# Decoder layer: the cross attention's outputs from fp32 products to three fp32r terms

### Which function is being tuned?

```python
V = einsum('bshd,hde->bshe', vh, Wh)                    # 2 heads of 128
scores = einsum('bshe,bthe->bhst', Q, K) / sqrt(hd)
masked = scores * Dn[None]                              # decay
A = maximum(abs(masked.sum(axis=0)), 1.0)               # sum over the whole batch
O = einsum('hst,bthe->bshe', A, V).reshape(b, s, dim)
Y = (O - mu) / sqrt(var + GN_EPS) * gn_gamma + gn_beta
W = relu(x @ wg_w)
return W * Y @ wo_w
...
```

### What does the change do?

`cross_out` runs six products per chunk with fp32r operands in place of two with fp32 operands. `aT` becomes a pair: VectorE writes the high part, then the low part. The values become pairs (`v_pair`), kept in buffers that are free by then, and in three new ones (`v_late`). The values of chunks 0 to 3 are still copied to `v_all` first, and split from there; those of chunks 4 to 7 are split straight from PSUM, without the copy. ScalarE makes the high parts, VectorE the low ones. TensorE waits for the splits before it writes the PSUM banks again that they read.

```diff
@@ -108,7 +108,8 @@
         dabs = sb("dabs", [P, KT * P])
         exp_warm = sb("exp_warm", [P, 1])
         mask_full = sb("mask_full", [P, 512])
-        aT = sb("aT", [P, KT, P])
+        aT = pair("aT", [P, KT, P])
+        v_late = [pair(f"v_late{n}", [P, KT, TOK]) for n in range(3)]
 
         x1nT_last = pair("x1nT_last", [P, KT, TOK])
         x2nT_0 = pair("x2nT_0", [P, KT, TOK])
@@ -133,6 +134,15 @@
         uT = (third_of(wqkv[1], 1, KT), third_of(wqkv[1], 2, KT)), (attT[0][:, :, :], attT[1][:, :, :])
         x2nT = tuple((a[:, :, :], b[:, :, :]) for a, b in (x2nT_0, x1nT_sets[0]))
         x1nT_full = qT[:, :, :]
+
+        def v_pair(c):
+            if c < 3:
+                return third_of(wqkv[2 * c // 3], 2 * c % 3, KT), third_of(wqkv[(2 * c + 1) // 3], (2 * c + 1) % 3, KT)
+            if c == 3:
+                return x2nT_0[0][:, :, :], x2nT_0[1][:, :, :]
+            if c == 4:
+                return wout
+            return v_late[c - 5][0][:, :, :], v_late[c - 5][1][:, :, :]
 
         def x1nT_of(c):
             if c == NC - 1:
@@ -201,7 +211,8 @@
         ag4, nm4, pe4, ps4, sh4, x2n0_sb, x2nd_sb, x2na_sb = map(
             sem, "ag4 nm4 pe4 ps4 sh4 x2n0_sb x2nd_sb x2na_sb".split())
 
-        dec_sb, abs_sb, aT_sb = map(sem, "dec_sb abs_sb aT_sb".split())
+        dec_sb, abs_sb, aT_hi, aT_lo = map(sem, "dec_sb abs_sb aT_hi aT_lo".split())
+        vs_hi, vs_lo = map(sem, "vs_hi vs_lo".split())
 
         o_ps, yT_ps, z_ps, x2nT_ps, up_ps, ex_ps, dn_ps = map(sem, "o_ps yT_ps z_ps x2nT_ps up_ps ex_ps dn_ps".split())
         yT_sb, z0p_sb, z0d_sb, z1_sb, zT_hi, zTd_lo, zTp_lo, x2_sb = map(
@@ -232,6 +243,8 @@
 
         VALUE_ORDER = (0, 1, 2, 3, 4, 5, 7, 6)
         O_BANKS = (o_bank, g_bank[1])
+        SPLIT_HI = (0, 1, 2, 3, 4, 5, 7, 6)
+        SPLIT_LO = (0, 1, 2, 3, 4, 5, 7, 6)
         WAKE = 21
         FILL = 5
 
@@ -597,6 +610,14 @@
                     act.activation(moe[:, t, :], bank[:, 0:D], ACT.Copy,
                                    scale=rw[c % 2][:, t:t + 1]).then_inc(moe_sb, 1)
 
+            def early_hi(c, copied):
+                act.wait_ge(*copied)
+                act.activation(v_pair(c)[0], v_all[:, c, :, :], ACT.Copy).then_inc(vs_hi, 1)
+
+            def late_hi(c, bank):
+                act.wait_ge(vx_ps, VALUE_ORDER.index(c) + 1)
+                act.activation(v_pair(c)[0], halves(bank), ACT.Copy).then_inc(vs_hi, 1)
+
             act.wait_ge(kp_ps, 1)
             copy_out(g_bank[0], kT[:, :, :], kp_sb)
             exps(NC - 1, 0)
@@ -611,24 +632,29 @@
             probsT_out(NC - 1, 3)
             act.wait_ge(vx_ps, 4)
             copy_out(o_bank, v_all[:, 3, :, :], va_sb)
+            early_hi(0, (va_sb, 1))
             act.wait_ge(x1nT_ps, 7)
             copy_out(u_bank[2], x1nT_of(6)[0], x1nT_hi)
+            early_hi(1, (vd_sb, 1))
             act.wait_ge(w_ps, 3)
             gate_out(2, u_bank[3])
             act.wait_ge(attT_ps, 8)
             copy_out(g_bank[0], attT[0][:, :, :], attT_hi)
+            early_hi(2, (vd_sb, 2))
             act.wait_ge(w_ps, 4)
             gate_out(3, u_bank[0])
+            early_hi(3, (va_sb, 2))
             act.wait_ge(sc_ps, 6)
             copy_out(u_bank[1], qpT[:, :, :], qp_sb)
-            act.wait_ge(vx_ps, 6)
-            copy_out(u_bank[2], v_all[:, 5, :, :], va_sb)
+            act.wait_ge(y_ps, 8)
+            late_hi(4, g_bank[1])
+            late_hi(5, u_bank[2])
+            late_hi(7, u_bank[3])
             act.wait_ge(x1nT_ps, 8)
             copy_out(g_bank[0], x1nT_full, xf_sb)
             act.wait_ge(xf_sb, 1)
             act.activation(x1nT_of(7)[0], x1nT_full, ACT.Copy).then_inc(x1nT_hi, 1)
-            act.wait_ge(vx_ps, 8)
-            copy_out(u_bank[0], v_all[:, 6, :, :], va_sb)
+            late_hi(6, u_bank[0])
             act.wait_ge(w_ps, 5)
             gate_out(4, g_bank[1])
             act.wait_ge(w_ps, 6)
@@ -965,6 +991,11 @@
             def values_out(c, bank):
                 dve.tensor_copy(v_all[:, c, :, :], halves(bank)).then_inc(vd_sb, 1)
 
+            def values_lo(c, whole):
+                hi, lo = v_pair(c)
+                dve.wait_ge(vs_hi, SPLIT_HI.index(c) + 1)
+                dve.tensor_tensor(lo, whole, hi.bitcast(F32), ALU.subtract).then_inc(vs_lo, 1)
+
             soften(NC - 1, 0)
             soften(NC - 1, 1)
             soften(NC - 1, 2)
@@ -982,15 +1013,18 @@
             att_out(NC - 1, 1, g_bank[1])
             dve.wait_ge(x1nT_hi, 7)
             lo_of(u_bank[2], x1nT_of(6), x1nT_lo)
+            values_lo(0, v_all[:, 0, :, :])
             dve.wait_ge(attT_hi, 8)
             lo_of(g_bank[0], attT, attT_lo)
+            values_lo(1, v_all[:, 1, :, :])
+            values_lo(2, v_all[:, 2, :, :])
             add_attention(7, o_bank)
             norm2_stats(7)
-            dve.wait_ge(vx_ps, 5)
-            values_out(4, g_bank[1])
+            values_lo(3, v_all[:, 3, :, :])
             norm2(7)
-            dve.wait_ge(vx_ps, 7)
-            values_out(7, u_bank[3])
+            values_lo(4, halves(g_bank[1]))
+            values_lo(5, halves(u_bank[2]))
+            values_lo(7, halves(u_bank[3]))
             dve.wait_ge(x1nT_hi, 8)
             dve.tensor_tensor(x1nT_of(7)[1], x1nT_full, x1nT_of(7)[0].bitcast(F32), ALU.subtract).then_inc(x1nT_lo, 1)
             dve.wait_ge(sc_ps, 8)
@@ -999,8 +1033,12 @@
             dve.scalar_tensor_tensor(out=dabs[:, :], in0=dec[:, :], scalar=-1.0, in1=dec[:, :],
                                      op0=ALU.mult, op1=ALU.max).then_inc(abs_sb, 1)
             dve.wait_ge(abs_sb, 1)
-            dve.tensor_scalar(aT[:, :, :].rearrange("p k n -> p (k n)"), dabs[:, :], 1.0, None,
-                              ALU.max).then_inc(aT_sb, 1)
+            flat_aT = tuple(a[:, :, :].rearrange("p k n -> p (k n)") for a in aT)
+            dve.tensor_scalar(flat_aT[0], dabs[:, :], 1.0, None, ALU.max).then_inc(aT_hi, 1)
+            dve.wait_ge(aT_hi, 1)
+            dve.scalar_tensor_tensor(out=flat_aT[1], in0=dabs[:, :], scalar=1.0, in1=flat_aT[0].bitcast(F32),
+                                     op0=ALU.max, op1=ALU.subtract).then_inc(aT_lo, 1)
+            values_lo(6, halves(u_bank[0]))
             dve.wait_ge(o_ps, 1)
             o_stats(0, o_bank)
             dve.wait_ge(o_ps, 2)
@@ -1316,9 +1354,16 @@
                 last.then_inc(vx_ps, 1)
 
             def cross_out(c, bank):
-                for h in range(KT):
-                    mm = pe.matmul(bank[:, :].rearrange("p (t h e) -> p t h e", t=TPC, h=KT)[:, :, h, :],
-                                   aT[:, h, :], v_all[:, c, h, :], start=True, stop=True)
+                v = v_pair(c)
+                pe.wait_ge(vs_hi, SPLIT_HI.index(c) + 1)
+                pe.wait_ge(vs_lo, SPLIT_LO.index(c) + 1)
+                for an, vn in ((0, 0), (0, 1), (1, 0)):
+                    if c == 0 and an == 1:
+                        pe.wait_ge(aT_lo, 1)
+                    for h in range(KT):
+                        mm = pe.matmul(bank[:, :].rearrange("p (t h e) -> p t h e", t=TPC, h=KT)[:, :, h, :],
+                                       aT[an][:, h, :], v[vn][:, h, :], start=(an == vn == h == 0), stop=(an == 1),
+                                       skip_group_check=True)
                 mm.then_inc(o_ps, 1)
 
             def stay_awake(products, bank=c_bank):
@@ -1449,16 +1494,19 @@
             pe.wait_ge(xf_sb, 1)
             last_cross_scores()
             cross_values(6, u_bank[0])
+            pe.wait_ge(vs_lo, SPLIT_LO.index(4) + 1)
             features(g_bank[1], wg, 0, x1nT_of(4), w_ps)
-            pe.wait_ge(aT_sb, 1)
+            pe.wait_ge(aT_hi, 1)
             cross_out(0, o_bank)
             cross_out(1, u_bank[1])
+            pe.wait_ge(vs_lo, SPLIT_LO.index(7) + 1)
             features(u_bank[3], wg, 0, x1nT_of(5), w_ps)
             features(g_bank[0], wg, 0, x1nT_of(6), w_ps)
             cross_out(2, c_bank)
             pe.wait_ge(on_sb, 2)
             turn(u_bank[2], on[0], yT_ps)
             cross_out(3, o_bank)
+            pe.wait_ge(vs_lo, SPLIT_LO.index(6) + 1)
             features(u_bank[0], wg, 0, x1nT_of(7), w_ps)
             pe.wait_ge(yT_sb, 2)
             turn(u_bank[2], on[1], yT_ps)
```

### Where does the old version spend its time?

The page is one execution under the profiler, slowest core; times in us unless marked ns, Lnnn a source line. Parts: engine busy times, 40 slices in busy tenths (PEclk is TensorE's granted clock), DMA queues, the critical chain, the costliest instruction groups (busy, mean ns, idle before and its releaser), DMA issues.

```text
span 206.2 us, 5999 instructions
## 1 busy us (share of the span) xinstructions
PE 198.6 (96%) x2417; PEld 188.5 (91%) x2417; DVE 163.1 (79%) x410; ACT 133.8 (65%) x266; POOL 85.6 (42%) x173
## 2 busy tenths in 40 slices
PE   7799998999999999999999999999999999999993
PEld 5598788999999999999998999999989999999992
DVE  1799598779679797998794994644899999998684
ACT  3557847757857958679588564245898877565520
POOL 3495864091091081373010010104789466663400
PEclk9999999999999999999999999999999999999999
DMA  6976695111111112201211200000000011020113
GB/s 181 384 250 163 182 304 161 37 42 37 38 37 36 41 40 47 60 21 35 54 29 38 46 3 0 3 0 0 0 5 0 0 54 51 3 100 3 52 54 102
DMA packets 14204, 13.89 MB, mean 67 GB/s; under 512 B 1888, under 2 KB 12768, under 8 KB 14048
## 3 DMA queue, kind: packets, MB, share of 16 engines
q1 hardware_dynamic: 13888, 13.39, 22.7%
q10 hardware_dynamic: 288, 0.12, 0.4%
HBM read 7.34 MB, written 2.10 MB: 46 GB/s over the span
## 4 chain that ended last, share of the span: by engine, by line
PE 81%; DVE 10%; ACT 3%; DMA 2%; issue 1%; DVEq 0%; SPq 0%; ACTq 0%
PE g_bank L1214 15%; PE g_bank L1199 11%; PE u_bank L1199 8%; PE u_bank L1248 6%; PE u_bank L1185 6%; PE c_bank L1214 4%; PE c_bank L1296 4%; PE o_bank L1263 4%; PE g_bank L1263 4%; PE u_bank L1239 3%; PE g_bank L1283 2%; DVE probs L812 2%; DVE rowmax L810 2%; PE u_bank L1214 2%; DMA wqkv_raw<-in_w_qkv_dram 2%; PE u_bank L1314 2%
## 5 line engine op out<-in xcount | busy, mean ns | idle before, releaser
L303 POOL TENSOR_TENSOR ve<-mv,ln_eps 128x2 f32<-128x2 f32 x16 | 3.1, 197 | 78.3 <-DVE mv L787 78.3
L493 ACT ACTIVATE probs<-probs 128x512 f32<-128x512 f32 x32 | 20.2, 630 | 17.2 <-DVE probs L812 16.7
L812 DVE TENSOR_TENSOR probs<-u_bank,rowmax 128x512 f32<-128x512 f32 x32 | 22.1, 691 | 1.1
L810 DVE TENSOR_REDUCE rowmax<-u_bank 128x8 f32<-128x512 f32 x32 | 21.6, 676 | 0.9 <-PE u_bank L1239 0.9
L501 ACT ACTIVATE probsT<-u_bank 128x512 f32<-128x512 f32 x32 | 18.5, 596 | 4.7 <-PE u_bank L1248 4.7
L1248 PE MATMUL u_bank<-first_sb,probs 128*128 128x128 f32 x128 | 18.7, 275 | 1.2 <-ACT probs L493 1.2
L1248 PEld LDWEIGHTS u_bank<-first_sb,probs 128*128 128x128 f32 x128 | 14.4, 140 | 2.2 <-ACT probs L493 1.8
L784 DVE BATCH_NORM_STATS2 bn<-x_all 128x6 f32<-128x256 f32 x32 | 12.0, 416 | 4.7 <-DMA x_all<-in_x_dram 4.4
L497 ACT ACTIVATE u_bank<-mask_full 128x512 f32<-128x512 f32 x28 | 15.2, 614 | 0.0
L1199 PE MATMUL g_bank<-hT_hi,wqkv_hi 128*128 128x256 f32 x64 | 11.5, 302 | 0.4 <-ACT hT_hi L470 0.3
L305 POOL TENSOR_TENSOR rs<-ve,minus_half 128x2 f32<-128x2 f32 x16 | 11.2, 698 | 1.3
(11 more groups left out here) (292 smaller groups left out, 618.3 us busy)
## 6 DMA issues: line engine op xcount, KB each, us to landing
v_pairs<-v_tok SPq DMA_DIRECT2D x32, 68.0 KB, 2.3
v_all<-in_ctx_dram SPq DMA_DIRECT2D x1, 2048.0 KB, 11.9
k_two<-kT SPq DMA_DIRECT2D x56, 32.0 KB, 2.0
out_dram<-x_all SPq DMA_DIRECT2D x7, 256.0 KB, 2.2
x_all<-in_x_dram SPq DMA_DIRECT2D x1, 1280.0 KB, 9.9
w_raw<-in_weights_dram SPq DMA_DIRECT2D x1, 1032.0 KB, 5.6
x_all<-in_x_dram SPq DMA_DIRECT2D x3, 256.0 KB, 4.7
wqkv_raw<-in_w_qkv_dram SPq DMA_DIRECT2D x3, 256.0 KB, 4.0
```

The costliest lines, as they stand in the source:

```text
L493: act.activation(p[:, :, :, :], p[:, :, :, :], ACT.Exp, scale=ATT_SCALE).then_inc(exp_sb, 1)
L810: dve.tensor_reduce(rowmax[:, j, :], bank, AX_X, ALU.max).then_inc(max_sb, 1)
L812: dve.tensor_tensor(probs[j][:, :, :, :].rearrange("p u h k -> p (u h) k"), bank, rowmax[:, j, :].unsqueeze(2).broadcast_to([P, TPC * KT * ...
```

### How fast was the old version?

| | before |
|---|---|
| time, median of 3 runs | 208.09 us (207.96 to 211.7) |
| profiled execution | 208.01 us, span 206.2 us |
| TensorE products busy (PE) | 198.6 us, 96% of the span |
| VectorE busy (DVE) | 163.1 us, 79% |
| ScalarE busy (ACT) | 133.8 us, 65% |
| GpSimd busy (POOL) | 85.6 us, 42% |
| chain that ended last | PE 81%, DVE 10%, ACT 3% |
| granted clock of TensorE | 1.0 |
| 128x512 from PSUM by ScalarE (L470) and by VectorE (L966) | 0.60 us and 0.69 us |
| fp32 scores, 128x256, VectorE (L999, then L1002) | 0.43 us, then 0.29 us |

### What was predicted before the run?

TensorE was taken to bound the kernel from 120 to 152 us; eight cross outputs, each 0.16 us shorter, free 1.3 us, of which 0.4 to 0.7 lasts with the splits hidden. Forecast 207.5 us, between 206.6 and 208.3.

### Did it help?

About level: a run takes 0.29% less time than it did.

| | before | after |
|---|---|---|
| time, median of 9 runs | 208.04 us | 207.43 us (207.37 to 207.65) |
| ratio to before, 95% interval | | 0.9971 (0.996 to 0.9981) |
| profiled execution | 208.01 us, span 206.2 us | 207.44 us, span 205.6 us |

The kernel became 0.61 us, 0.3%, faster. Two lines of the page after give the busy time of each engine with its share of the span, and the shares of the chain that ended last (the work followed back from the last instruction, at each step to what released it).

What follows compares the result with a forecast made beforehand.

Steps and rivals of the forecast that it cites:

- The size of a cross output: TensorE's cross outputs: six fp32r products take 0.71 us instead of 0.87, 0.16 shorter each, 1.3 us over eight.
- The splits were said to hide: Before the first cross output: added passes, 3.6 us on ScalarE and 4.6 on VectorE, fit into idle time.
- The scores' high part: Ahead of the first cross output: three late splits replace two copies; ready about 137.3 instead of 137.15 us.
- The 0.9 us of room: Before the first cross output: the scores' high part comes 0.9 us before TensorE asks for it.
- The feared case: Late splits delay scores or first statistics beyond the 0.9 us of room; 1 us lost beyond the gain, 208.6 us.
- Most of the rest is lost to ScalarE, as expected: At the second projection: TensorE some 1.1 us early, ScalarE's release at most 0.5; 0.4 to 0.7 of 1.3 us lasts.
- The term that was mis-sized: ScalarE's stretch of output, gate and rounding from 146.62 us: starts after three cross outputs, at most 0.5 us early.
- its range of 0.4 to 0.7: Whole kernel: of the 1.3 us saved on TensorE's cross outputs, 0.4 to 0.7 us is expected to last.

### Why was the prediction right, but for one term?

**The main cause.** TensorE's products of the first three cross outputs became 0.16 us shorter each. These outputs come ahead of ScalarE's run of normalizations, gate and rounding that releases TensorE's second output projection, so they bring TensorE and ScalarE forward together. What the last five save on TensorE alone is spent waiting for ScalarE; before the change TensorE already waited 0.17 us for it at this projection. With three terms for the first three outputs alone the kernel took 207.51 us, with all eight 207.43, with the last five alone 208.05, and before 208.04. So 0.53 of the 0.61 us come from the first three, and the other 0.08 are within the error of these times.

**The size of a cross output.** It was put at 0.71 us for six fp32r products, from twelve in 1.42 us elsewhere in the kernel, against 0.87 for two fp32 products. The chain after shows 0.70 and 0.71. An fp32 product of 256 columns took 0.43 us here and an fp32r product 0.12. The Trainium skill, page "FP8 and Floating Point Precision", section "TensorE Precision Notes", says that a true fp32 product is four passes of the array, high and low parts each with each. An estimate from it, three passes for four, is 0.65 us for a cross output; the trace has 0.71, so three terms cost 0.82 of an fp32 product here and not 0.75.

**The splits were said to hide, and did.** The added passes, put at 3.6 us of ScalarE and 4.6 us of VectorE, were placed into idle time ahead of the first cross output; by 138.18 us they had made ScalarE busy 3.2 us longer and VectorE 3.8, and TensorE stayed full. With all splits but fp32 products the kernel took 208.09 us, within the error of before. The scores' high part was expected ready at 137.3 us and ends at 137.24 (136.95 and 0.29). The 0.9 us of room ahead of TensorE was counted to the first cross output at 138.18 us in the chain before; TensorE loads these scores as weights earlier, at 137.98 us after, so the room was 0.74 us, and it was enough. The feared case, splits that hold up the scores or the first statistics, did not come.

**Most of the rest is lost to ScalarE, as expected.** Eight outputs free 1.28 us of TensorE, and 0.61 reached the end. The last five outputs lie behind the point where ScalarE has its input for the long run of output, gate and rounding. TensorE runs ahead and waits for it twice, as the starts of its products show: the seventh output, a transposition, the eighth output and the second projection, before:

```profile
150.25 1.03 PE L1320 MATMUL c_bank<-v_all,aT 128*128 128x256 f32 x4
...
151.12 0.60 PE L1185 MATMUL u_bank<-first_sb,w_raw 128*128 128x128 f32 x4
...
151.56 1.03 PE L1320 MATMUL o_bank<-v_all,aT 128*128 128x256 f32 x4
...
152.35 0.75 PE L1214 MATMUL g_bank<-later_hi,wqkv_hi 128*128 128x256 f32 x4
```

and after:

```profile
149.39 0.40 PE L1364 MATMUL c_bank<-v_late_hi,aT_hi 128*128 128x256 f32 x2
...
150.34 0.66 PE L1223 MATMUL u_bank<-first_sb,w_raw 128*128 128x128 f32 x4
...
150.75 0.48 PE L1364 MATMUL o_bank<-v_late_hi,aT_hi 128*128 128x256 f32 x2
...
151.77 0.74 PE L1252 MATMUL g_bank<-later_hi,wqkv_hi 128*128 128x256 f32 x4
```

Counted from the first cross product (138.02 us before, 138.10 after), TensorE is 0.94 us early at the seventh output, which is nearly all that six outputs save. It is 0.86 us early at the transposition, 0.89 at the eighth output and 0.66 at the second projection. Each of the two outputs between should have added 0.16, so 0.24 us is lost at the transposition and 0.39 at the projection, together all that did not last in this stretch. The rows of waits say the same for the transposition, 0.28 us for ScalarE, but at the projection only 0.27 against 0.17 before. The rest of that loss does not stand in the rows of waits, which count from the weight loads: by the modelled ends of the products, the eighth output's still ran when the projection began before (until 152.59 us), and after they were done at 151.71 us, ahead of it. Behind 151.77 us nothing more is lost or won: the last feature product of TensorE ends 0.6 us earlier than before (194.63 instead of 195.23 us), and the whole span is 0.6 us shorter.

**The term that was mis-sized.** The prediction let ScalarE's stretch begin at most 0.5 us earlier, from three outputs of 0.16. Its normalization of the third output began 0.57 us earlier by the clock of the trace, and 0.65 us earlier counted from the first cross product (7.95 instead of 8.60 us), so more than three outputs give. By the bound of 0.5 us no more than 0.5 could have lasted; that 0.61 did not miss the forecast is owed to its range of 0.4 to 0.7, which went beyond that bound without a reason given. The 0.17 us more come from GpSimd. These are its four small operations on the third output's statistics, with VectorE's two gates beside them, before:

```profile
144.80 0.90 DVE L226 TENSOR_TENSOR w_raw<-w_raw,wT_all 128x256 f32<-128x256 f32 x2
144.83 0.45 POOL L379 TENSOR_TENSOR ve_o<-mv_o,gn_eps 128x2 f32<-128x2 f32 x1 [1.96 <-DVE mv_o L787]
145.23 0.19 POOL L380 TENSOR_TENSOR neg_mean_o<-mv_o,minus_one 128x2 f32<-128x2 f32 x1
145.38 0.87 POOL L382 TENSOR_TENSOR rs_o<-ve_o,minus_half 128x2 f32<-128x2 f32 x1
146.39 0.20 POOL L385 TENSOR_TENSOR shift_o<-neg_mean_o,rs_o 128x2 f32<-128x2 f32 x1
```

and after:

```profile
144.44 0.19 POOL L392 TENSOR_TENSOR ve_o<-mv_o,gn_eps 128x2 f32<-128x2 f32 x1 [1.66 <-DVE mv_o L813]
144.56 0.91 DVE L237 TENSOR_TENSOR w_raw<-w_raw,wT_all 128x256 f32<-128x256 f32 x2 [0.20 <-ACT w_raw L585]
144.58 0.45 POOL L393 TENSOR_TENSOR neg_mean_o<-mv_o,minus_one 128x2 f32<-128x2 f32 x1
144.99 0.69 POOL L395 TENSOR_TENSOR rs_o<-ve_o,minus_half 128x2 f32<-128x2 f32 x1
145.82 0.19 POOL L398 TENSOR_TENSOR shift_o<-neg_mean_o,rs_o 128x2 f32<-128x2 f32 x1
```

The same operation takes 0.19 or 0.45 us, and 0.69 or 0.87. Before, VectorE's two gates run from 144.80 to 145.70 us, and the first three operations all start beside them. After, the first operation starts 0.39 us earlier, ahead of the gates (144.56 us), and one of the two long cases is gone: the shift is ready at 146.01 us, as ScalarE is ending the rounding before it (145.50 us and 0.63), so a still earlier shift would have found ScalarE busy. With three terms for the last five outputs alone the third operation took 0.87 us again, with the first three alone 0.69. The Trainium skill, page "SBUF — State Buffer", section "SBUF: two separate sides", says that GpSimd and a VectorE operation with two SBUF inputs lock a pair of ports against each other for a whole instruction; the gates are such operations. For GpSimd the rows agree: the operations of 0.45 us start inside the first gate and end 0.05 or 0.06 us behind it, at 145.28 us before and 145.03 after. For VectorE they do not: after, the power operation runs from 144.99 to 145.68 us, and the second gate, which starts behind it at 145.01, is done at 145.46, after 0.45 us against 0.42 for the first. That the ports are the reason was not tested by itself.

**What ScalarE's stretch is made of.** It is not ScalarE's passes alone. With one gate pass of about 0.5 us moved behind the stretch the kernel took 207.29 us, only 0.14 less, because ScalarE then waited 0.26 us for the shift of the fourth output, which comes from VectorE and GpSimd. In that loop GpSimd's first operation took 0.55 us, 0.36 more than the 0.19 of an undisturbed one; no run here takes that away. Two loops are within a tenth or two of a microsecond of each other here.

### What carries over to other kernels?

Before counting a shorter product eight times, find the point in the stage where another engine has its input for the rest of the stage: if that engine sets the pace behind it, only what comes before the point counts, and here it was three of eight. The added passes cost next to nothing here because each landed in a wait of its engine that the timeline shows, which is worth checking one by one. When a chain through ScalarE, VectorE and GpSimd is nearly as long as ScalarE's own queue, taking work from ScalarE alone uncovers the chain.

### What was not expected of the hardware?

A GpSimd operation on 128x2 elements took 0.19 to 0.22 us, but longer wherever it started inside a VectorE operation on two SBUF tensors: it then ended 0.05 or 0.06 us behind that operation, in all ten long cases of each of the six traces of this case. So it took what was left of the VectorE operation, up to 0.57 us in all. After, for example:

```profile
146.37 0.66 DVE L241 TENSOR_TENSOR wqkv_hi<-w_raw,wqkv_hi 128x512 fp32r<-128x512 f32 x1
...
146.53 0.55 POOL L392 TENSOR_TENSOR ve_o<-mv_o,gn_eps 128x2 f32<-128x2 f32 x1 [0.52 <-DVE mv_o L813]
```

An operation that started 0.02 us ahead of the VectorE operation was not lengthened. The power operation on as many elements took about 0.7 us, or 0.87 where it started inside a gate. Which of the two it was depended here on a shift of 0.39 us, and it was worth about 0.17 us to ScalarE's start.
